# A DMA load schedule and one TensorE wait in a relative-position attention stage

## The chip, the cores and the metric

The kernel runs on one core of one Trainium2 chip. The metric is the device time of one execution in microseconds (us); lower is better. TensorE is PE in the profile (PEld its weight loads), VectorE DVE, ScalarE ACT, GpSimd POOL, SyncE SP.

## The reference, cut to what matters

One layer on 16 sequences of 512 positions and 128 features: a layer norm, then the sum of the input, an attention with relative positions, and a second attention with a mixture of experts behind it. The change is inside the first attention alone, which has 16 heads of 8 features:

```python
q, k, v = proj(Wq, bq), proj(Wk, bk), proj(Wv, bv)          # (B, H, S, 8)
idx = jnp.clip(pos[None, :] - pos[:, None], -20, 20) + 20    # 41 distances
attn1 = jnp.einsum('bhqd,bhkd->bhqk', q, k)
attn2 = jnp.einsum('bhqd,qkd->bhqk', q, rel_k[idx])
attn = jax.nn.softmax((attn1 + attn2) / scale, axis=-1)
w1 = jnp.einsum('bhqk,bhkd->bhqd', attn, v)
w2 = jnp.einsum('bhqk,qkd->bhqd', attn, rel_v[idx])
out = (w1 + w2).transpose(0, 2, 1, 3).reshape(B, S, E) @ Wo.T + bo
```

## The kernel before

The program is three stages in a row: `attend` (the attention above, up to about 1480 us of the profile), `mix` and `experts`. Only `attend` changes.

`attend` handles one sequence after the other; a sequence is called a row (b, 0 to 15). A row is 16 units (u, 0 to 15); a unit is 128 queries of 4 heads. The 128 queries of tile t = u // 4 are taken in blocks of 32. In each unit PE writes the scores of two pairs of blocks (L469), DVE adds the relative part in a window (L644) and takes the maximum over each row of scores (L679), ACT takes the exponentials (L818), PE transposes the exponentials of the unit before into one of two banks of PSUM (L481), ACT and DVE copy them out in turn (L792 the even ones, L661 the odd ones), and PE multiplies the transposed ones of three units before by V (L502). The two transposing banks, `pt0` and `pt1`, are shared by everything that is not a score or a product with V: a list of jobs gives each job the next bank in turn, and `bank_free` makes PE wait until the job that had the bank last is copied out.

Beside this, the projections of the row after the next are made (`prep`). In units 10, 11, 14 and 15 PE makes the products `qr` of q with the table of distances, two jobs for the two halves of the heads, one on partitions 0 to 63 and one on 64 to 127 (L451). The jobs of `qr` come right behind the four transposes of their unit, so the first has the bank that ACT empties (L792), the second the one that DVE empties (L661). ACT copies both out (L737, L738).

q, k and kl (k with another bias) of a row are cut into three bf16 parts each, stored in DRAM (`scr_parts`) a row or two ahead, and read back for the next row by 18 DMAs in `load_qk` (L272). They stand in the list `STACK`: for each of q, k and kl, and for each half of the partitions, one DMA of three slots (24 rows of 8 KB), one of two slots (16 rows) and one of one slot (8 rows). `SPREAD[u]` says how many of the 18 are issued in unit u of the row before. PE waits for all 18 at unit 0 of the next row, ahead of its first scores (L554).

SP issues all the DMAs of the stage, in one order that the code fixes; an instruction waits for its semaphore and everything behind it waits too. Within a unit SP first issues stores of `prep`, then in units 2, 6, 10, 14 `load_win` (four reads into `a_raw`, L290), in units 1, 5, 9, 13 `read_features` (four reads `a_left`, L302, and four `a_feat`, L308, of exponentials that were stored earlier), then the share of `load_qk`, and at last, when ACT has the exponentials of the unit, their two stores `scr_probs` (L391). `read_features` first waits (L296) until the stores of the last full tile have landed: in unit 13 those up to unit 11.

Of the kernel before, what the change touches and what calls it, by code (L numbers as in the profile page):

```python
# [94 lines left out]
def jobs_before(b, job, bank=None):  # L95

    def count(jobs):
        return sum(bank is None or JOBS.index(x) % 2 == bank for x in jobs)

    earlier = JOBS[:JOBS.index(job)]  # L100
    return sum(count(OF_ROW[n]) for n in range(-LEAD, b)) + count([x for x in earlier if x in OF_ROW[b]])


def bank_of(job):
    return JOBS.index(job) % 2
# [8 lines left out]
def attend(nc, w, scr):  # L114
# [11 lines left out]
    with ExitStack() as ctx:  # L126
# [57 lines left out]
        ident_in = sem("ident_in")  # L184

        STACK = [(n, par, group) for n in range(3) for par in range(2) for group in range(PARTS)]
        SPREAD = [0, 0, 0, 2, 2, 2, 2, 2, 2, 1, 2, 2, 1, 0, 0, 0]
        QK_IN = 16 * len(STACK)
        left_in, win_left, win_band, win_ok = sem("left_in"), sem("win_left"), sem("win_band"), sem("win_ok")
        qk_in, win_in = [sem(f"qk_in{s}") for s in range(2)], sem("win_in")  # L190
# [20 lines left out]
        def need(eng, sm, b, per_row, c):  # L211

            value = b * per_row + c
            if not (isinstance(value, int) and value <= 0):
                eng.wait_ge(sm, value)
# [5 lines left out]
        def bank_free(eng, b, job):  # L221

            need(eng, pt_ev[bank_of(job)], jobs_before(b, job, bank_of(job)), 1, 0)

        def job_read(eng, b, job):

            need(eng, pt_ev[bank_of(job)], jobs_before(b, job, bank_of(job)), 1, 1)
# [17 lines left out]
        def _(sp):  # L245
# [18 lines left out]
            def load_qk(b, s, chosen):  # L264

                for n, par, group in chosen:

                    slots = [slot for slot in range(SLOTS) if Q_PART[slot] == group]
                    part, step = (group, 0) if n == 0 else (0, P * S)
                    rows_in = scr["parts"][b, n, part, par * HALF:(par + 1) * HALF]  # L270
                    at = par * HALF + slots[0] * HD
                    sp.dma_start((Q, K, KL)[n][s][at:at + len(slots) * HD].rearrange("p g q -> p (g q)"),  # L272
                                 bass.AP(rows_in.tensor, rows_in.offset, [[step, len(slots)], [G * S, HD], [1, G * S]])
                                 ).then_inc(qk_in[s], 16)
# [75 lines left out]
            def row(b, s, m, first=False, tail=False, lead=False):  # L350
                last = isinstance(b, int) and b == B - 1
                for u in range(12 if tail else UNITS):
# [19 lines left out]
                    if not tail and not last:  # L372
                        done = sum(SPREAD[:u])
                        load_qk(b + 1, 1 - s, STACK[done:done + SPREAD[u]])
                    if not first and u == 3:
# [44 lines left out]
        def _(pe):  # L420
# [4 lines left out]
            def prep(b, u):  # L425
                n = b + LEAD
                if n >= B:
                    return
                for job in PREP:
                    if job[0] != u:  # L430
                        continue
                    bank = b_pt[bank_of(job)][:, 0]
                    bank_free(pe, b, job)
                    if job[1] == "xt":
                        pe.wait_ge(xn_ok, n + 1)
                        for t in range(NT):
                            ins = nc.tensor.transpose(bank[:, t * P:(t + 1) * P], X[:, t, :], ident[:])
                    elif job[1] in ("q", "k"):
                        job_read(pe, b, (3, "xt", 0))
                        ins = nc.tensor.matmul(bank, (wq if job[1] == "q" else wk)[:], XNT[:], start=True, stop=True)  # L440
                    elif job[1] == "v":
                        for t in range(NT):
                            ins = nc.tensor.matmul(bank[:, t * P:(t + 1) * P], XNT[:, t * P:(t + 1) * P], wv[:],
                                                   start=True, stop=True)
                    else:
                        job_read(pe, b, (5, "q", 0))
                        if job[2] == 0:
                            bank_free(pe, b, (u, "qr", 1))
                        t, hf = (10, 11, 14, 15).index(u), job[2]
                        rows_of = slice(hf * HALF, hf * HALF + HALF)  # L450
                        ins = nc.tensor.matmul(bank[:, 0:G * FAR], T[0][rows_of, t * P:(t + 1) * P],  # L451
                                               relx[rows_of, hf::2, :], start=True, stop=True)
                    ins.then_inc(pt_ps, 1)
# [92 lines left out]
            def row(b, s, m, first=False, tail=False, lead=False):  # L546
                if lead:
                    for u in range(UNITS):
                        prep(b, u)
                    pe.wait_ge(const_ok, N_CONST_OK)  # L550
                    return
                for u in range(10 if tail else UNITS):
                    if u == 0 and not tail:
                        pe.wait_ge(qk_in[s], m * QK_IN + QK_IN)  # L554
                    for pair in ((0, 1), (2, 3)):
                        if not tail:
                            scores(b, u, pair, s)
                        if pair[0]:
                            if u > 2 and not tail:
                                attended(b, u - 3, s)  # L560
                                if first and u == 3:

                                    warm_up(nc, b_w[:, 0, 0:P], ident[:], WARM)
                            elif u < 3 and not first:
                                attended(b - 1, u + UNITS - 3, 1 - s)
                        for j in pair:
                            if (u and not tail) or (u == 0 and not first):
                                transpose(b, u, j)
                    if u % 4 == 1 and not (first if u < 8 else tail):
                        weigh(b, u)  # L570
                    if u % 4 == 0 and not (first if u < 8 else tail):
                        features(b, u)
                    if u == 9 and not first:
                        project(b)
                    prep(b, u)

            for u in range(UNITS):
                prep(-LEAD, u)
# [1120 lines left out]
def program(nc, a, out):  # L1699
    scr = {  # L1700
        "y": nc.dram_tensor("scr_y", (B, P, NT, E), F32, kind="Internal").ap(),
        "xn": nc.dram_tensor("scr_xn", (B, P, NT, E), F32, kind="Internal").ap(),
        "x1": nc.dram_tensor("scr_x1", (B, P, NT, E), F32, kind="Internal").ap(),
        "v": nc.dram_tensor("scr_v", (B, P, NT, E), F32, kind="Internal").ap(),
        "parts": nc.dram_tensor("scr_parts", (B, 3, PARTS, P, S), BF16, kind="Internal").ap(),
        "qr": nc.dram_tensor("scr_qr", (B * NT + 1, P, H * FAR), F32, kind="Internal").ap(),
        "qr0": nc.dram_tensor("scr_qr0", (B, QBLK, NT * NJ, NQB, NJ), F32, kind="Internal").ap(),
    }
    scr["probs"] = nc.dram_tensor("scr_probs", (2 * (MARGIN + P * H * WIN),), F32, kind="Internal").ap()
    attend(nc, a, scr)  # L1710
    mix(nc, a, scr)
    experts(nc, a, scr, out)
# [57 lines left out]
```

## Time and profile before

| | us |
|---|---|
| median of 3 executions | 2470.07 |
| lowest and highest | 2466.72, 2471.77 |
| the profiled execution | 2466.72 |
| its span | 2464.9 |
| end of `attend` in it | about 1480 |

| engine | busy us | share of the span |
|---|---|---|
| PE | 2128.0 | 86% |
| DVE | 1864.7 | 76% |
| ACT | 1619.9 | 66% |
| POOL | 1030.4 | 42% |

The span is the time between the first and the last instruction of the profiled execution, 1.8 us less than its own time. Busy shares are means over three stages of different kind. An "idle before" time is what an engine stood still ahead of an instruction, with what ended it.

### The profile page before, as it was taken

What the parts mean: (1) busy time and instruction counts of PE and PEld (TensorE: products, weight loads), DVE (VectorE), ACT (ScalarE), POOL (GpSimd) and SP (SyncE); (2) the same over time, 40 slices, a digit from 0 to 9 for tenths busy, and PEclk for the clock granted to TensorE, in tenths of its full rate; (3) what the DMA queues carried; (4) which work ended last, traced back from release to release, by engine and by line L of the source; (5) the groups of instructions that cost most, each with busy time, mean ns of one, the idle gap of its engine ahead of it and who ended that gap; (6) DMA issues with size and microseconds to landing.
All of it is one profiled execution on the core that took longest, in us unless ns stands there. A gap on an engine that the chain in (4) does not pass through costs nothing. (4 is left out here: it accounts for less than half of the span.)

```text
span 2464.9 us, 77225 instructions
## 1 busy us (share of the span) xinstructions
PE 2128.0 (86%) x27816; PEld 1444.4 (59%) x27816; DVE 1864.7 (76%) x4151; ACT 1619.9 (66%) x4178; POOL 1030.4 (42%) x1270
## 2 busy tenths in 40 slices
PE   3388888888888888888888888599999978999999
PEld 1266566666666666666666666356666645666665
DVE  1388888888888888888888889367676756877777
ACT  2288888888888888888888878367777752323222
POOL 4246655655656656556655554200000003333332
PEclk7699999999999999999999999789999998999999
DMA  3355655555655655555555554200100110010110
GB/s 101 104 123 130 149 137 120 148 134 121 149 130 127 147 136 129 140 134 128 144 134 125 136 119 83 46 23 26 39 26 26 38 61 26 30 35 26 32 32 18
DMA packets 571232, 228.63 MB, mean 93 GB/s; under 512 B 465590, under 2 KB 543030, under 8 KB 566326
## 3 DMA queue, kind: packets, MB, share of 16 engines
q1 hardware_dynamic: 570934, 224.63, 36.8%
q8 instruction: 191, 3.13, 0.5%
q14 instruction: 107, 0.88, 0.1%
HBM read 129.61 MB, written 94.90 MB: 91 GB/s over the span
## 5 line engine op out<-in xcount | busy, mean ns | idle before, releaser
L818 ACT ACTIVATE a_probs<-a_bank_s,a_neg_max 128x512 f32<-128x512 f32 x1024 | 695.0, 685 | 134.0 <-DVE a_neg_max L679 131.0
L679 DVE TENSOR_REDUCE a_neg_max<-a_bank_s 128x2 f32<-128x1024 f32 x512 | 627.1, 1225 | 55.6 <-DVE a_bank_s L644 1.9
L481 PE MATMUL a_bank_pt<-a_ident,a_probs 128*128 128x128 f32 x4096 | 588.2, 284 | 64.8 <-ACT a_feat_t L830 42.9
L481 PEld LDWEIGHTS a_bank_pt<-a_ident,a_probs 128*128 128x128 f32 x4096 | 444.1, 143 | 201.0 <-issue 67.5
L792 ACT ACTIVATE a_probs_t<-a_bank_pt 128x512 f32<-128x512 f32 x512 | 306.0, 598 | 138.7 <-PE a_bank_pt L481 136.9
L661 DVE COPY a_probs_t<-a_bank_pt 128x512 f32<-128x512 f32 x512 | 349.7, 683 | 26.9 <-PE a_bank_pt L481 21.9
L502 PE MATMUL a_bank_o<-a_probs_t,a_v 128*32 128x128 f32 x8192 | 285.4, 281 | 1.4 <-issue 0.2
L644 DVE TENSOR_TENSOR a_bank_s<-a_bank_s,a_win 128x144 f32<-128x144 f32 (+2 forms) x640 | 161.3, 271 | 148.2 <-PE a_bank_s L469 145.3
L1537 ACT ACTIVATE e_gate<-e_bank_g 128x512 f32<-128x512 f32 x144 | 85.9, 597 | 273.9 <-PE e_bank_g L1476 273.9
L502 PEld LDWEIGHTS a_bank_o<-a_probs_t,a_v 128*32 128x32 f32 x8192 | 215.0, 112 | 58.1 <-issue 39.6
L937 POOL TENSOR_TENSOR a_win<-a_raw,a_band 128x1152 f32<-128x1152 f32 x64 | 168.9, 2639 | 105.2 <-issue 73.8
L1484 PEld LDWEIGHTS e_bank_y<-e_w,e_hid 128*128 128x128 f32 x1152 | 149.4, 192 | 95.2 <-issue 56.5
L818 ACT ACTIVATION_READ_ACCUMULATOR a_probs<-a_bank_s,a_neg_max 128x1 f32 x1024 | 203.7, 199 | 0.0
L1226 DVE TENSOR_REDUCE m_neg_max<-m_bank_s 128x2 f32<-128x1024 f32 x128 | 156.7, 1225 | 60.3 <-PE m_bank_s L1190 53.1
L1323 ACT ACTIVATE m_probs<-m_bank_s,m_neg_max 128x512 f32<-128x512 f32 x256 | 173.5, 683 | 13.4 <-DVE m_neg_max L1226 5.0
L469 PE MATMUL a_bank_s<-a_kl,a_q 48*32 48x204 bf16 (+14 forms) x3840 | 156.1, 275 | 20.3 <-ACT a_probs L818 20.0
L1199 PEld LDWEIGHTS m_bank_pt<-m_ident,m_probs 128*128 128x128 f32 x1024 | 112.4, 143 | 99.0 <-issue 82.7
L1289 POOL TENSOR_TENSOR m_rms<-m_rms,m_pows 128x4 f32<-128x4 f32 x16 | 16.1, 1008 | 368.8 <-DVE m_rms L1239 368.8
L1484 PE MATMUL e_bank_y<-e_w,e_hid 128*128 128x128 f32 x1152 | 156.0, 279 | 16.0 <-DVE e_hid L1646 16.0
L469 PE MATMUL a_bank_s<-a_k,a_q 48*32 48x512 bf16 (+15 forms) x4096 | 166.0, 289 | 0.0
L451 PE MATMUL a_bank_pt<-a_relx,a_t 64*128 64x320 f32 x256 | 62.1, 503 | 112.0 <-DVE a_probs_t L661 64.8
L1561 DVE SCALAR_TENSOR_TENSOR e_y<-e_bank_y,e_comb,e_y 128x128 f32<-128x128 f32 x512 | 143.9, 344 | 12.2
(163 smaller groups left out, 3489.7 us busy)
## 6 DMA issues: line engine op xcount, KB each, us to landing
scr_probs<-a_probs SPq DMA_DIRECT2D x512, 72.0 KB, 2.4
a_raw<-scr_qr SPq DMA_DIRECT2D x256, 96.0 KB
scr_qr<-a_qr SPq DMA_DIRECT2D x64, 320.0 KB, 3.6
a_feat<-scr_probs SPq DMA_DIRECT2D x256, 78.0 KB, 2.4
scr_parts<-a_sp SPq DMA_DIRECT2D x144, 128.0 KB, 2.4
a_left<-scr_probs SPq DMA_DIRECT2D x256, 64.0 KB, 2.5
a_q<-scr_parts SPq DMA_DIRECT2D x32, 192.0 KB
a_k<-scr_parts SPq DMA_DIRECT2D x32, 192.0 KB
```

What stands on the lines that cost most here:

```text
L469: ins = nc.tensor.matmul(b_s[g * QBLK:(g + 1) * QBLK, p, a:z], Q[s][par:par + ROWS, half, at:at + QBLK], keys[s][par:par + ROWS, half, a:z ...
L481: ins = nc.tensor.transpose(b_pt[bank_of(job)][:, 0, t * P:(t + 1) * P], probs[(u - 1) % 4][:, j, MAX_REL + t * P:MAX_REL + (t + 1) * P], ...
L502: ins = nc.tensor.matmul(out, V[s][:, V_SLOTS.index((edge, kt)), j, hh * 24:hh * 24 + 32], blocks[:, :, :, kt * P + j * QBLK:kt * P + (j + ...
L644: ins = nc.vector.tensor_tensor(near, near, bass.AP(own.tensor, own.offset, [own.ap[0], [step, n], [1, z - a]]), ALU.add)
L661: nc.vector.tensor_copy(probs_t[(u - 1) // 2 % 2][:, spot(u - 1, PLACES[j]), :], b_pt[bank_of(job)][:, 0, :]).then_inc(pt_ev[bank_of(job)], 1)
L679: nc.vector.tensor_reduce(neg_max[:, 2 * pair:2 * pair + 2], b_s[:, 2 * pair:2 * pair + 2, :], AX.X, ALU.max, negate=True).then_inc(max_ok, 1)
L792: nc.scalar.activation(probs_t[(u - 1) // 2 % 2][:, spot(u - 1, PLACES[j]), :], b_pt[bank_of(job)][:, 0, :], ACT.Copy).then_inc(pt_ev[bank ...
L818: nc.scalar.activation(probs[u % 4][:, j, MAX_REL:MAX_REL + S], b_s[:, j, :], ACT.Exp, bias=neg_max[:, j:j + 1], accum_out=sums[:, t, PLAC ...
L937: nc.gpsimd.tensor_tensor(win[t % 2][:], over, band[:].rearrange("p (o h c) -> p o h c", o=1, h=1) .to_broadcast([P, NQB, NJ, WIN]), ALU.m ...
L1226: nc.vector.tensor_reduce(neg_max[:, 2 * pair:2 * pair + 2], b_s[:, 2 * pair:2 * pair + 2, :], AX.X, ALU.max, negate=True).then_inc(max_ok, 1)
L1323: nc.scalar.activation(probs[:, j, :], b_s[:, j, :], ACT.Exp, bias=neg_max[:, j:j + 1], accum_out=sums[s][:, u, j:j + 1]).then_inc(exp_ok, 1)
L1484: ins = nc.tensor.matmul(b_y[k][:, t * P:(t + 1) * P], hid[k][:, t * P:(t + 1) * P], w2[:, e, :], start=True, stop=True)
```

## The change

One wait goes, and the 18 loads of q, k and kl are issued in other units:

```diff
-        SPREAD = [0, 0, 0, 2, 2, 2, 2, 2, 2, 1, 2, 2, 1, 0, 0, 0]
+        SPREAD = [0, 0, 0, 2, 1, 1, 2, 2, 1, 1, 2, 1, 2, 2, 1, 0]
...
                     else:
                         job_read(pe, b, (5, "q", 0))
-                        if job[2] == 0:
-                            bank_free(pe, b, (u, "qr", 1))
                         t, hf = (10, 11, 14, 15).index(u), job[2]
```

The wait that goes stood ahead of the first of two `qr` products and was for the bank of the second. On PE, around the `qr` products of unit 10 of a row, the program of before has these rows; `a_s_pt_ev1` and `a_s_pt_ev0` are the semaphores that say that bank 1 and bank 0 are copied out:

```order
L481 MATMUL a_bank_pt<-a_ident,a_probs 128x128 [waits a_s_exp_ok,a_s_pt_ev0]
L481 MATMUL a_bank_pt<-a_ident,a_probs 128x128 x3
L451 MATMUL a_bank_pt<-a_relx,a_t 128x320 [waits a_s_pt_ev0,a_s_pt_ev1]
L451 MATMUL a_bank_pt<-a_relx,a_t 128x320 [waits a_s_pt_ev1,a_s_pt_ev0]
L469 MATMUL a_bank_s<-a_kl,a_q 32x236 [waits a_s_exp_ok]
```

and that of the change these:

```order
L479 MATMUL a_bank_pt<-a_ident,a_probs 128x128 [waits a_s_exp_ok,a_s_pt_ev0]
L479 MATMUL a_bank_pt<-a_ident,a_probs 128x128 x3
L449 MATMUL a_bank_pt<-a_relx,a_t 128x320 [waits a_s_pt_ev1]
L449 MATMUL a_bank_pt<-a_relx,a_t 128x320 [waits a_s_pt_ev1,a_s_pt_ev0]
L467 MATMUL a_bank_s<-a_kl,a_q 32x236 [waits a_s_exp_ok]
```

The order is the same (lines below the cut have moved up by two); the first product has lost its wait for the other bank.

On SP, from the end of unit 11 to the end of unit 14 of a row, before:

```order
L272 DMA a_kl<-scr_parts 24x1x4096
L272 DMA a_kl<-scr_parts 16x1x4096
L391 DMA scr_probs<-a_probs 128x2x72 x2
L250 DMA a_x<-in_x 128x4x128
L339 DMA scr_qr<-a_qr 128x640
L272 DMA a_kl<-scr_parts 8x4096
L391 DMA scr_probs<-a_probs 128x2x72 x2
L302 DMA a_left<-scr_probs 32x16x32 x4
L308 DMA a_feat<-scr_probs 32x16x39 x4
L391 DMA scr_probs<-a_probs 128x2x72 x2
L290 DMA a_raw<-scr_qr 32x4x192 x4
L391 DMA scr_probs<-a_probs 128x2x72 x2
```

and with the change:

```order
L272 DMA a_kl<-scr_parts 24x1x4096
L391 DMA scr_probs<-a_probs 128x2x72 x2
L250 DMA a_x<-in_x 128x4x128
L339 DMA scr_qr<-a_qr 128x640
L272 DMA a_kl<-scr_parts 16x1x4096
L272 DMA a_kl<-scr_parts 8x4096
L391 DMA scr_probs<-a_probs 128x2x72 x2
L302 DMA a_left<-scr_probs 32x16x32 x4
L308 DMA a_feat<-scr_probs 32x16x39 x4
L272 DMA a_kl<-scr_parts 24x1x4096
L272 DMA a_kl<-scr_parts 16x1x4096
L391 DMA scr_probs<-a_probs 128x2x72 x2
```

followed by the four reads `a_raw`, the last load (`a_kl`, 8 rows) and the stores of unit 14. Of the 18 loads, five now stand behind the stores of unit 11 (before: one), three of them behind the eight reads of unit 13, and of these the last behind the four reads of unit 14. The moves earlier in the row are of the same kind: unit 4 issues one load for two, unit 5 one for two, unit 8 one for two.

## Rows read from the trace of the kernel before

**Rows 1.** Busy time by stretch, with granted clock and DMA share; most of the attention.

```profile
core 0: us, PE busy (x) PEld busy (x) DVE busy (x) ACT busy (x) POOL busy (x), PEclk, DMA share, GB/s
200.00:1385.00 1185.00, 1022.28 (x17563) 732.89 (x17562) 998.23 (x2068) 963.64 (x2473) 686.73 (x941) 0.98 0.56 135
```

**Rows 2.** Line L451 on PE: idle time before it, us and times, by releaser.

```profile
  DVE a_probs_t L661: 64.8, 56
```

**Rows 3.** Timeline, unit 10 of a row: start us, us, what, idle before.

```profile
800.03 0.59 ACT L792 ACTIVATE a_probs_t<-a_bank_pt 128x512 f32<-128x512 f32 x1
800.73 0.68 DVE L661 COPY a_probs_t<-a_bank_pt 128x512 f32<-128x512 f32 x1
...
801.55 0.90 PE L451 MATMUL a_bank_pt<-a_relx,a_t 64*128 64x320 f32 x4 [1.42 <-DVE a_probs_t L661]
...
802.36 0.18 ACT L737 ACTIVATE a_qr_first<-a_bank_pt 128x8 f32<-128x8 f32 x1
802.38 0.32 PE L469 MATMUL a_bank_s<-a_kl,a_q 48*32 48x236 bf16 x8
...
802.87 0.32 DVE L644 TENSOR_TENSOR a_bank_s<-a_bank_s,a_win 128x144 f32<-128x144 f32 x1 [1.46 <-PE a_bank_s L469]
802.92 1.09 PE L481 MATMUL a_bank_pt<-a_ident,a_probs 128*128 128x128 f32 x8
...
807.40 0.90 PE L451 MATMUL a_bank_pt<-a_relx,a_t 64*128 64x320 f32 x4 [1.01 <-DVE a_probs_t L661]
```

**Rows 4.** The row before it: PE timeline of the same place, and the clock.

```profile
709.33 0.90 PE L451 MATMUL a_bank_pt<-a_relx,a_t 64*128 64x320 f32 x4 [1.42 <-DVE a_probs_t L661]
...
716.54 0.90 PE L451 MATMUL a_bank_pt<-a_relx,a_t 64*128 64x320 f32 x4 [0.88 <-DVE a_probs_t L661]
```

**Rows 5.** Busy time by stretch around that `qr` product.

```profile
707.20:710.60 3.40, 1.95 (x27) 1.03 (x25) 1.88 (x3) 3.11 (x12) 0.23 (x1) 1.00 0.60 92
710.60:714.00 3.40, 3.30 (x40) 2.51 (x44) 2.73 (x5) 2.39 (x8) 3.01 (x7) 0.51 0.71 131
```

**Rows 6.** DMA issues of the same row, units 11 to 14: start us, us, what.

```profile
720.37 1.40 SPq L272 DMA_DIRECT2D a_kl<-scr_parts  x2
...
722.30 1.05 SPq L391 DMA_DIRECT2D scr_probs<-a_probs  x2
...
724.30 3.68 SPq L339 DMA_DIRECT2D scr_qr<-a_qr  x1
728.03 0.33 SPq L272 DMA_DIRECT2D a_kl<-scr_parts  x1
728.51 0.92 SPq L391 DMA_DIRECT2D scr_probs<-a_probs  x2
732.34 1.93 SPq L302 DMA_DIRECT2D a_left<-scr_probs  x4
734.31 2.08 SPq L308 DMA_DIRECT2D a_feat<-scr_probs  x4
736.43 1.00 SPq L391 DMA_DIRECT2D scr_probs<-a_probs  x2
737.55 2.72 SPq L290 DMA_DIRECT2D a_raw<-scr_qr  x4
```

**Rows 7.** The first scores of the next row on PE.

```profile
741.11 0.20 PE L469 MATMUL a_bank_s<-a_kl,a_q 48*32 48x44 bf16 x4
```

**Rows 8.** What SP waited for from 200 to 1385 us: us, times, longest.

```profile
SPq L296 <- DMA scr_probs<-a_probs: 103.8, 30, 6.2
```

**Rows 9.** Busy time by stretch: with few other transfers, and under the reads of unit 13.

```profile
702.00:705.00 3.00, 3.00 (x41) 2.67 (x40) 2.11 (x9) 2.60 (x7) 1.45 (x5) 1.00 0.14 50
733.50:738.00 4.50, 3.50 (x76) 2.37 (x76) 2.93 (x7) 3.98 (x12) 1.85 (x2) 1.00 0.89 145
```

**Rows 10.** DMA issues of one of the loads, 640 to 1385 us: count, size.

```profile
a_kl<-scr_parts SPq DMA_DIRECT2D x16, 192.0 KB
```

## The prediction, made before the changed kernel ran

> **What bounds the kernel now.** I first read the busy time by stretch, since the change touches only the attention. There PE, DVE and ACT are busy 86, 84 and 81% of the time [rows 1]: no engine is the bound. A row of 16 units takes about 92 us (PE's `qr` of unit 10 stands at 709.33 and at 801.55 in two rows that follow each other, [rows 3, 4]), and its length is set by a ring of hand-overs between the three. So a wait counts only where the others have no slack at the same place, and what all three need at once counts in full. Next I read the two places that the change touches: the idle time before the `qr` products, and the order and times of SP's DMA issues with what SP waits for.
>
> **The wait that goes.** PE stood still 64.8 us in 56 places before `qr`, each time until DVE had copied its bank [rows 2]; that is 14 rows of four. At one place [rows 3] ACT's copy ends at 800.62 and DVE's at 801.41; both products start at 801.55 and PE's next work, the scores, at 802.38, so the pair takes 0.83 us. With the change the first starts at about 800.76 (the 0.14 us from DVE's end to PE's start, put behind ACT's), the second at 801.55. One product alone isn't in the trace: it lasts at least half of 0.83, 0.42, and at most all of it. I take 0.55, nearer to the half since the two follow each other on one engine. The scores then come 0.28 us sooner (0 to 0.41). DVE, which stood still 1.46 us for them, gets it all. But PE's next transposes at 802.92 wait for ACT's copies of `qr`, and ACT began these at 802.36, when its own exponentials were done, not when PE was: there nothing is gained. I count 0.5 us a row for the four places together (0 to 1.6, four times the 0.41), 7 us in all if nothing else is late.
>
> **The clock.** In one row the same product is followed by a stretch in which PE's granted clock is 0.51, half of 2.4 GHz, for 3.4 us; before it PE was busy 1.95 us of 3.40 [rows 5]. From unit 10 to 11 this row takes 7.21 us (709.33 to 716.54, [rows 4]), the next, without it, 5.85 (801.55 to 807.40, [rows 3]). One such stretch costs 1.36 us. The mean clock of 0.98 over 1185 us [rows 1] stands for a loss of 18 to 30 us of full clock (0.975 to 0.985), or 1.7 us each: 10 to 17 stretches, nearly one a row. I take 11. The first product, started sooner, fills part of the idle time ahead of it and may keep the clock up: 0 to 15 us (11 x 1.36) to be won, and as much to be lost again if PE is made idle elsewhere.
>
> **The loads that move.** Here I looked at whether the 18 loads are spread widely over the DMA engines, because a store issued right behind two of them (722.30, [rows 6]) is still out at 732.34, when SP's wait for it ends: 9 us. SP lost 103.8 us in 30 such waits [rows 8]. From 702 to 705 us, while SP stood in one, the DMA engines were busy 0.14 of their time at 50 GB/s [rows 9]. That is 2.2 of 16 engines at 22 GB/s each. So a few engines work through a queue of loads, and every store, which has a part on each engine, lands behind it. A load of 192 KB in 24 rows [rows 10] on three engines is 64 KB on each: 2.9 us. The one of 16 rows I take at the same 2.9 us on two of the same engines, the one of 8 rows at next to nothing.
>
> The Trainium skill has the rule for this (DMA: Bandwidth & Descriptors, "Why a DMA increments its semaphore by 16 and not by 1"): a hardware-issued DMA uses as many engines as divide the slowest dimension of both sides, and always the lowest-numbered ones. By it the loads of three and of two slots always meet on the first two engines and the load of 8 rows runs on eight. If loads took other engines in turn, the moved ones would not queue behind each other and the late load below would be gone. The 2.2 busy engines fit the rule; which ones they are, no row shows.
>
> Twelve of the 18 loads are such slices, 12 x 2.9 = 35 us of a 92 us row on the first engine. Now the row of [rows 6], worked again with the change, from the stores of unit 11. They have one slice less right ahead of them, so they land at 732.3 - 2.9 = 729.4, and the wait of unit 13 ends there (the 3.68 us issue at 724.30 lies before it and is covered). The eight reads take SP 4.05 us (732.34 to 736.39): 733.5. Then come the two loads that are new in this place, 1.4 us as at 720.37: 734.9. Their data starts some 1.3 us later, so two slices end at 742.1 at the earliest. On the engine, though, they stand behind the 128 KB load of unit 12 (2.9 us from about 730.5, with `a_x` and `scr_qr` ahead of it: 733.5) and behind the eight reads, which kept all engines busy 0.89 of 4.5 us [rows 9], 4.0 us: 737.5. Two slices more: 743.4, and the light last load with them, since SP issues it by 739.1 (stores 1.0, `a_raw` 2.7, the load 0.4). PE needs all 18 at 741.11 [rows 7], about 743.5 is 2.4 us late. The bounds: 742.1 less slack elsewhere, so nothing or 1 us; and slices that take 4 us when `a_raw` and stores run beside them, three of them from 733.5 on, 3.3 us more: 5.7 us late.
>
> Behind this wait on PE stand the first scores of the row; DVE, ACT and the transposes all wait for them, so it counts in full. It also swallows what the `qr` places give: SP's chain from unit 9 on doesn't run at PE's pace, and a row can't start sooner than its loads land. There are 15 row starts that wait for such loads: 15 x 2.4 = 36 us (0 to 86).
>
> A wait of over 2 us at the row start is longer than the idle time ahead of the half-clock stretch in [rows 5]. I count one new stretch in every second row, 15 x 0.5 x 1.36 = 10 us (0 to 20). The present ones at `qr` don't lower the sum, as the loads' landing doesn't depend on them.
>
> Sum: 2466.7 (the profiled execution, 1.8 us over its span) + 36 + 10 = 2513. The profiled execution was the lowest of three, 3.4 us under the median of 2470.1; I forecast 2514.
>
> **Rivals.** *The loads land in time (faster).* If a slice is 2.4 us rather than 2.9, or SP's issue of `scr_qr` no longer stalls for 3.68 us and the whole chain gains on that, the last data is there before 741. Then the `qr` places give 7 us and the clock up to 15: 2466.7 - 7 = 2460 down to 2445, middle 2453. For it: from 732.34 on SP issues without a stall [rows 6], 8.8 us before the need, so before the change the queue has drained in good time. Against it: five loads, four of them slices, now come behind the point where one light one stood, and only one slice less ahead of it. *The queue is worse (slower still).* Slices of 4 us under the reads of unit 13, 5 us a row and a half-clock stretch in each: 2466.7 + 15 x 6.4 = 2563. It decides if the first engine also holds the row's first reads back, so that the next row's features come late. *Nothing that can be measured.* The loads are late by less than 0.5 us a row, and `qr` pays it back: 2467 to 2474.
>
> **How the numbers follow.** Late loads as worked out: 0.60. Worse queue: 0.12. In time: 0.21. A wash: 0.07. The likeliest alone has 2480 to 2550. With a fifth left out on both ends, half of the faster case and most of the worse one, the range is 2455 to 2552. A difference under 0.2% (5 us) can't be told from none here. Faster by more: 0.20; slower by more: 0.73; within it 0.07.
>
> **What would show it.** PE's first scores of a row (L467 there) have an idle time of 2 to 3 us before them, put down to a DMA or to nothing the profile sees, 15 times; rows of 94 to 97 us; granted clock low behind the row start. SP's wait ahead of `a_left` in unit 13 is shorter than before. The two `qr` products start about 0.8 us apart, and the idle time put down to DVE ahead of them shrinks. If the row start shows no wait at all, the engine queue was read wrong and the prediction with it; if it shows one and rows are still short, the `qr` and clock terms were too small.

## The result, and the profile after

| | before | changed |
|---|---|---|
| median, us | 2470.81 (4 runs, 2466.72 to 2471.77) | 2532.58 (4 runs, 2526.67 to 2538.84) |
| ratio, 95% interval | 1 | 1.0238 (1.0206 to 1.0268) |
| profiled execution, us | 2466.72 | 2522.24 |
| its span, us | 2464.9 | 2520.4 |
| last PE work of the attention, us | 1573.3 | 1624.1 |

The change makes the kernel 59 us slower (2.38% of 2470; the ratio comes from runs of both kernels on the same chips, and the medians of the table lie 62 us apart). The forecast was 2514 us with a range of 2455 to 2552; the measured time lies in it, 19 us above the forecast. One figure ahead of the prediction was wrong: the attention ends at 1573.3 us, not at about 1480; its last full row begins at 1468.44. Nothing was worked out from it. Of the 55.5 us between the two spans 50.8 arise in the attention.

The waits of the changed kernel over its whole span (us in total, times, longest) have a line that the kernel before doesn't have:

```profile
PE a_bank_s L467 <- DMA a_kl<-scr_parts: 45.9, 15, 5.9
```

L467 are the scores (L469 before). PE waits at each of the 15 row starts for a load of kl, 3.06 us on average. Busy time by stretch, over the stretch of [rows 1] (us, busy us of PE, PEld, DVE, ACT and POOL, granted clock, DMA share, GB/s):

```profile
200.00:1385.00 1185.00, 1033.54 (x16958) 726.10 (x16957) 966.32 (x1997) 924.72 (x2383) 665.53 (x910) 0.96 0.54 130
```

PE has done fewer instructions than before (16,958 for 17,563) and yet been busy longer, 1033.5 us for 1022.3. The lower clock, 0.96 instead of 0.98, is one part of that; the other is that the two `qr` products, which lay over each other for 0.90 us [rows 3], now keep PE busy for 1.58 us a place (below). The kernel with the loads alone changed (experiment 1) has the clock of 0.96 too, does 16,898 instructions and is busy for 1003.4 us only. DVE and ACT have done less too: 3.4% and 3.6% fewer instructions in the same time. The row start that answers to [rows 6] and [rows 7] has this timeline, SP's issues and PE (start us, us, what, idle before):

```profile
740.70 3.71 SPq L302 DMA_DIRECT2D a_left<-scr_probs  x4
744.45 2.12 SPq L308 DMA_DIRECT2D a_feat<-scr_probs  x4
746.62 1.41 SPq L272 DMA_DIRECT2D a_kl<-scr_parts  x2
...
749.12 1.81 SPq L290 DMA_DIRECT2D a_raw<-scr_qr  x4
...
750.98 0.57 SPq L272 DMA_DIRECT2D a_kl<-scr_parts  x1
...
757.44 0.22 PE L467 MATMUL a_bank_s<-a_kl,a_q 48*32 48x44 bf16 x4 [2.13 <-DMA a_kl<-scr_parts]
757.45 0.12 PEld L467 LDWEIGHTS a_bank_s<-a_k,a_q 48*32 48x32 bf16 x8
757.46 0.61 PE L467 MATMUL a_bank_s<-a_k,a_q 48*32 48x512 bf16 x8
758.00 1.57 PEld L479 LDWEIGHTS a_bank_pt<-a_ident,a_probs 128*128 128x128 f32 x8 [0.42 <-issue]
758.00 1.97 PE L479 MATMUL a_bank_pt<-a_ident,a_probs 128*128 128x128 f32 x8
```

The two slices are issued from 746.62 and the last, light load at 750.98; the scores start at 757.44, 5.9 us after that last load's issue is over (751.55). Behind the wait the same eight transposes take 1.97 us that take 1.09 at full clock [rows 3]. The clock of the five microseconds from there on:

```profile
758.00:763.00 5.00, 5.00 (x67) 3.77 (x60) 3.74 (x6) 2.05 (x5) 3.95 (x3) 0.50 0.04 14
```

It is at 1.2 GHz with PE busy throughout, after a wait of 2.13 us. And unit 10 of a row in the changed kernel, which answers to [rows 3]:

```profile
247.92 0.59 ACT L790 ACTIVATE a_probs_t<-a_bank_pt 128x512 f32<-128x512 f32 x1
...
248.56 1.58 PE L449 MATMUL a_bank_pt<-a_relx,a_t 64*128 64x320 f32 x4 [0.55 <-ACT a_probs_t L790]
248.61 0.68 DVE L659 COPY a_probs_t<-a_bank_pt 128x512 f32<-128x512 f32 x1
...
249.34 0.29 PEld L449 LDWEIGHTS a_bank_pt<-a_relx,a_t 64*128 64x128 f32 x2 [0.49 <-DVE a_probs_t L659]
...
250.08 0.32 PE L467 MATMUL a_bank_s<-a_kl,a_q 48*32 48x236 bf16 x8
...
250.62 1.09 PE L479 MATMUL a_bank_pt<-a_ident,a_probs 128*128 128x128 f32 x8
```

The first `qr` product starts when ACT's copy ends, the second 0.78 us later when DVE's ends (249.29). The wait is gone as it should be: PE's idle time before L449 (L451 before the change) for ACT and DVE is

```profile
  ACT a_probs_t L790: 51.9, 112
  DVE a_probs_t L659: 24.9, 56
```

76.8 us together; before, it was 64.8 for DVE [rows 2] and 76.5 for ACT, 141.3. That these 64 us brought nothing has to be explained; some 38 of them (56 x 0.68) are no saving at all, since PE now spends 0.68 us more a place on the same two products.

### The profile page after: what moved, and what is told of

Read it like the earlier page. It is cut to its first block and busy times, and to the rows that moved or that the text cites. A ratio compares the mean times of both kernels' runs of the same rounds, so it can differ in the third digit from the quotient of the medians.

```text
span 2520.4 us, 77225 instructions
## 1 busy us (share of the span) xinstructions
PE 2192.5 (87%) x27816; PEld 1473.3 (58%) x27816; DVE 1866.2 (74%) x4151; ACT 1614.9 (64%) x4178; POOL 1032.2 (41%) x1270
## 5 line engine op out<-in xcount | busy, mean ns | idle before, releaser
L479 PE MATMUL a_bank_pt<-a_ident,a_probs 128*128 128x128 f32 x4096 | 597.9, 288 | 63.3 <-ACT a_feat_t L828 41.6
L479 PEld LDWEIGHTS a_bank_pt<-a_ident,a_probs 128*128 128x128 f32 x4096 | 452.3, 144 | 201.4 <-issue 74.5
L500 PE MATMUL a_bank_o<-a_probs_t,a_v 128*32 128x128 f32 x8192 | 294.5, 287 | 1.2 <-issue 0.2
L500 PEld LDWEIGHTS a_bank_o<-a_probs_t,a_v 128*32 128x32 f32 x8192 | 221.4, 115 | 61.8 <-issue 42.1
L467 PE MATMUL a_bank_s<-a_kl,a_q 48*32 48x204 bf16 (+14 forms) x3840 | 156.4, 275 | 65.3 <-DMA a_kl<-scr_parts 45.9
L467 PE MATMUL a_bank_s<-a_k,a_q 48*32 48x512 bf16 (+15 forms) x4096 | 171.1, 299 | 0.0
L467 PEld LDWEIGHTS a_bank_s<-a_kl,a_q 48*32 48x32 bf16 x3840 | 59.5, 89 | 186.4 <-issue 172.7
L449 PE MATMUL a_bank_pt<-a_relx,a_t 64*128 64x320 f32 x256 | 101.3, 510 | 62.0 <-ACT a_qr L736 36.5
```

What stands on the lines that cost most here:

```text
L467: ins = nc.tensor.matmul(b_s[g * QBLK:(g + 1) * QBLK, p, a:z], Q[s][par:par + ROWS, half, at:at + QBLK], keys[s][par:par + ROWS, half, a:z ...
L479: ins = nc.tensor.transpose(b_pt[bank_of(job)][:, 0, t * P:(t + 1) * P], probs[(u - 1) % 4][:, j, MAX_REL + t * P:MAX_REL + (t + 1) * P], ...
L500: ins = nc.tensor.matmul(out, V[s][:, V_SLOTS.index((edge, kt)), j, hh * 24:hh * 24 + 32], blocks[:, :, :, kt * P + j * QBLK:kt * P + (j + ...
```

## The experiments

The theory: (A) the loads land late, because loads on few DMA engines queue behind each other, and this makes up all of the loss; the wait at `qr` is worth a little and is swallowed. Rivals: the wait's removal itself costs; the half clock makes the loss; (B), formed on the way: it is not the queue but the point of issue. Each ratio is to runs of the kernel before on the same chip, and differences in us are worked out from the ratios, times 2470; differences of the medians are up to 5 us larger or smaller.

**1. The two halves of the change apart.** Only the table, and only the wait:

```diff
# the loads only
-        SPREAD = [0, 0, 0, 2, 2, 2, 2, 2, 2, 1, 2, 2, 1, 0, 0, 0]
+        SPREAD = [0, 0, 0, 2, 1, 1, 2, 2, 1, 1, 2, 1, 2, 2, 1, 0]
# the wait only
-                        if job[2] == 0:
-                            bank_free(pe, b, (u, "qr", 1))
```

> The loads are issued as in the change, the wait ahead of the first qr product stays. Theory (the loads land late at each row start, and the removed wait is worth next to nothing): slower than before by 50 to 65 us, ratio 1.020 to 1.027, with PE idle 2 to 3 us before the first scores of a row, 15 times. Rival (the two qr products, which no longer run beside each other and take 1.5 us for 0.83, cost the time by themselves or by the clock): near before, within 10 us.

> Only the wait ahead of the first qr product is taken away; the loads are issued as before. Theory: a place of two qr products gives 0.1 us (the pair ends 0.09 us sooner after DVE's copy, as in the trace of the change), 56 places, and the clock as before: 2 to 8 us faster, ratio 0.997 to 0.999. If the first product also keeps the clock up, 15 to 20 us faster, ratio 0.993. Rival (the lost overlap of the two products costs): slower by 5 us or more.

Measured: the loads only 2533.65 us, ratio 1.0240 (1.0207 to 1.0273); the wait only 2452.67 us, 0.9929 (0.9916 to 0.9943). The waits of the kernel with the loads only:

```profile
PE a_bank_s L469 <- DMA a_kl<-scr_parts: 47.9, 14, 12.0
```

So the loads alone lose the 59 us of the whole change, and the wait alone gains 17. Where the loads are late the gain of 17 us is gone, to within the 11 us or so that the two intervals leave together: a row can't start before its data. Busy time of the wait-only kernel in the stretch of [rows 1]:

```profile
200.00:1385.00 1185.00, 1058.86 (x17800) 745.37 (x17790) 1011.07 (x2093) 970.88 (x2506) 697.68 (x954) 0.99 0.57 137
```

The starts of the first scores behind the `qr` products of units 10, 11, 14 and 15 divide a row in four; those behind unit 15's are the first scores of the next row, so the third part ends with the row start and the fourth lies behind it. In the traces the parts, worked out from these starts, are (us; in brackets a part with a half-clock stretch in it):

| | 10 to 11 | 11 to 14 | 14 to the row start | row start to 10 | sum without half clock |
|---|---|---|---|---|---|
| before | 5.85 (7.22) | 17.83 | 5.90 | 61.27 | 90.85 |
| wait only | 5.66 (7.08) | 17.64 | 5.71 | 61.02 | 90.03 |
| changed | 5.66 (7.07) | 17.64 | 8.65 (mean) | 63.03 (mean) | |

Each place gives 0.19 us or a little more, 0.82 a row, 11.5 us in 14 rows. Of 14 rows compared, 11 had a half-clock stretch behind a `qr` place before and 5 with the wait gone; six fewer at 1.37 us are 8 us. Together 19.7, and the runs differ by 17 (14 to 21). The changed kernel has these shorter parts too, and 3 half-clock stretches there in 14 rows; its third part has the wait in it, 6.3 to 11.6 us.

**2. The same bytes without loads on few engines.** The changed kernel, each load cut by slot, so that 36 DMAs of 8 rows (64 KB each) take the place of 18 with 24, 16 or 8 rows:

```diff
+                    for k, slot in enumerate(slots):
+                        rows_in = scr["parts"][b, n, part + (k if step else 0), par * HALF:(par + 1) * HALF]
+                        at = par * HALF + slot * HD
+                        sp.dma_start((Q, K, KL)[n][s][at:at + HD].rearrange("p g q -> p (g q)"),
+                                     bass.AP(rows_in.tensor, rows_in.offset, [[G * S, HD], [1, G * S]])
+                                     ).then_inc(qk_in[s], 16)
```

> The changed kernel, but each load of three or two slots is cut into one DMA per slot of 8 rows (36 DMAs of 64 KB for 18), in the same places. Theory (the loads are late because those of three and two slots run on three and two DMA engines, 64 KB on each): a DMA of 8 rows spreads over eight engines, 2.9 us become 0.4 us, the loads land before the row start and no wait is left there: ratio 0.99 to 1.003 to before. Rival (the loads are late because SP issues them late, or the DMA engines as a whole are full): SP has 18 issues more, some 8 us a row, so slower than the change, ratio 1.03 or more.

Measured: 2442.35 us, 0.9880 (0.9862 to 0.9898). That is 88 us less than the uncut kernel with the same order. No row start waits for a DMA any more, and SP's own wait for the stores of `scr_probs`, 103.8 us in 30 times in the kernel before [rows 8], is (200 to 1385 us)

```profile
SPq L297 <- DMA scr_probs<-a_probs: 0.4, 1, 0.4
```

In the uncut changed kernel it is 66.4 us, also in 30 times. So the stores landed late because these loads were long on few engines: the same bytes in the same places of the order, in pieces of 8 rows, delay them no more. The expectation was 0.99 to 1.003; the kernel is faster than that. The rule of the Trainium skill that the prediction used (DMA: Bandwidth & Descriptors, "Why a DMA increments its semaphore by 16 and not by 1": the largest number up to 16 that divides the slowest dimension of both sides, on the lowest-numbered engines) would put a load of 24 rows, cut in three, on three engines, one of 16 rows, cut in two, on two, and one of 8 rows on eight. The traces agree: the semaphore that counts the loads is written 96 times a row before the cut and 324 times after it. With one write at each issue and one for each engine that has finished, 18 loads on 3, 2 and 8 engines give 6 x 4 + 6 x 3 + 6 x 9 = 96, and 36 loads on 8 engines give 36 x 9 = 324. The numbers of the engines no run shows; that the light load meets the slices on two of them is shown in experiment 4.

**3. The cut alone, and with the wait gone.** The same cut in the kernel before (with its order of loads), once with the wait at `qr` and once without:

> Before, with each load of three or two slots cut into one DMA per slot of 8 rows (36 for 18), the wait ahead of qr kept. Theory (before, the loads landed some 6 us ahead of the need and no engine waited for them or for what stands behind them on the DMA engines, but POOL's feature work): 0.997 to 1.001, nothing gained for PE. Rival (the full first DMA engines cost time in before too, and this is what made the version of the change with 36 loads 10 us faster than the removed wait alone): ratio 0.992 to 0.996.

> The loads stay in the units of the kernel before, the wait at qr goes, and each load is cut by slot into DMAs of 8 rows (36 instead of 18). Apart, the wait gave 17 us and the cutting 10 to 17 us, of which the profile showed some 10 in the lead-in to the first row. Theory A (the two gains are at different places): they add, 2472 - 17 - 10 = 2445 us, ratio 0.987 to 0.992, and the lead-in is 9 to 10 us shorter. Rival (what the wait gives is taken back by SP, which has 18 more issues a row, some 6 us of its time): no better than the wait's removal alone, 2452 us. With the changed order of the loads the cut kernel took 2442; if the order matters nothing once no load sits on few engines, this one lies within 5 us of that.

Measured: cut only 2454.69 us, 0.9927 (0.9901 to 0.9953); cut and wait gone 2432.75 us, 0.9855 (0.9837 to 0.9874), better than every other kernel here, 36 us under the kernel before and 95 under the changed one. The cut alone was expected to give nothing (0.997 to 1.001); its rival was right. The two gains add (18 and 17.5 us), so they are at different places (theory A of that expectation), and the rival that SP's 18 more issues a row eat the gain falls. Against the cut kernel with the order of the change it is 6 us faster, and the two intervals just overlap: the order of the change costs little once the loads are cut, but that it costs nothing isn't shown. But the cut does nothing in the steady rows: with the cut alone a row takes 92.1 us on average, as long as before (92.0), although SP's wait is gone there too (4.3 us in 4). The gain that the trace shows lies ahead of the first row, where all 18 loads of row 0 are issued at once. First scores of row 0 before:

```profile
97.84 0.22 PE L469 MATMUL a_bank_s<-a_kl,a_q 48*32 48x44 bf16 x4
```

and with cut and wait gone:

```profile
81.09 0.23 PE L468 MATMUL a_bank_s<-a_kl,a_q 48*32 48x44 bf16 x4
```

In the others it is 96.17 us (wait only), 90.18 (cut only) and 87.40 (cut, order of the change). What SP waits for in the first 120 us, before and in the best kernel:

```profile
SPq L286 <- DMA scr_qr<-a_ident: 19.6, 1, 19.6
```

```profile
SPq L287 <- DMA scr_qr<-a_ident: 6.6, 1, 6.6
```

A small store issued behind the 18 loads holds SP for 19.6 us before and for 6.6 to 14.6 us in the three cut kernels. Why these three differ by 8 us among themselves stays open, and part of the 17 us that the best kernel starts earlier is that. Nor does the trace show all of the cut's gain: its profiled execution was 2459.45 us, 7 us under that of before, where the medians are 18 apart.

**4. Which of the moved loads is late.** Six kernels with the wait at `qr` kept and only the table changed. Units 0 to 10 are listed where they differ from before; "light" is the last load of the 18, of 8 rows.

```diff
-        SPREAD = [0, 0, 0, 2, 2, 2, 2, 2, 2, 1, 2, 2, 1, 0, 0, 0]
+        SPREAD = [0, 0, 0, 2, 1, 1, 2, 2, 1, 1, 2, 3, 3, 0, 0, 0]  # all by unit 12
+        SPREAD = [0, 0, 0, 2, 2, 2, 2, 2, 2, 1, 2, 2, 0, 1, 0, 0]  # light in 13
+        SPREAD = [0, 0, 0, 2, 2, 2, 2, 2, 2, 1, 2, 0, 0, 3, 0, 0]  # three in 13, none in 11, 12
+        SPREAD = [0, 0, 0, 2, 1, 1, 2, 2, 1, 1, 2, 1, 2, 3, 0, 0]  # the change's, light in 13
+        SPREAD = [0, 0, 0, 2, 2, 2, 2, 2, 2, 1, 2, 2, 0, 0, 1, 0]  # light in 14
+        SPREAD = [0, 0, 0, 2, 2, 2, 2, 2, 2, 1, 2, 0, 0, 2, 1, 0]  # two in 13, light in 14
```

All by unit 12:

> Loads as in the change up to unit 11, then 3 in unit 11 and 3 in unit 12 and none later: all stand ahead of the reads of unit 13. SPREAD is 0,0,0,2,1,1,2,2,1,1,2,3,3,0,0,0; the wait ahead of qr stays. Theory (it is the loads behind the stores of unit 11 that count, by their slices on the first engine): four slices queue there from about 722 to 734, the landing is near 737 of 741, so no wait at the row start: ratio 0.999 to 1.004. Rival (the total of the loads, wherever they stand after unit 5, fills the first engine to the row's end): still 1 to 2 us late a row, ratio 1.006 to 1.015.

Light in 14:

> Before, with one thing moved: the last load (8 rows, kl) from unit 12 to unit 14, as in the change. SPREAD is 0,0,0,2,2,2,2,2,2,1,2,2,0,0,1,0. Theory (a load of 8 rows runs on eight engines and is light, and nothing heavy stands ahead of it): it is issued by 740 or sooner and lands about 2 us later, near PE's need at 741: 0 to 1 us late a row, ratio 1.000 to 1.007. Rival (it is the last load's late issue, not the slices on a few engines, that makes the changed kernel slow): as slow as the change, ratio 1.015 to 1.027.

Two in 13, light in 14, none in 11 and 12:

> Before, with the last three loads moved behind the reads of unit 13, as in the change, and all the others left: SPREAD is 0,0,0,2,2,2,2,2,2,1,2,0,0,2,1,0. Theory (the two loads of unit 13 are two slices on the same engines, behind the reads): the first engine has one slice less ahead of the reads than in the change, so the wait at the row start is 2.9 us shorter or so, 0 to 1.5 us a row: ratio 1.002 to 1.015. Rival (whatever is issued in unit 13 or later is late by itself): as the change, 1.020 or more.

The change's order, light in 13:

> The order of the loads is that of the change up to unit 12; the last load of 8 rows is issued in unit 13, behind the two slices and ahead of the four reads of unit 14, instead of behind those reads. The wait at qr stays. Theory A (the queue on the first engines: the two slices of unit 13 land too late): the lateness at the row start stays near the 3 us of the change, since the slices are where they were, and the time is 2515 to 2535 us. Theory B (the issue of the last load behind the four reads of unit 14 is what comes late; in the experiment that moved it alone this made two thirds of the loss): the slices are issued some 5 us before the need and land in time in most rows; the lateness falls to under 1 us a row and the time is 2472 to 2490 us. If it comes between, both share.

Light in 13:

> The kernel before with its last load (8 rows) moved from unit 12 to unit 13 only, behind the eight reads and ahead of the four of unit 14. In unit 14 the same move cost 37 us. Theory B (what cost there is the issue behind the reads of unit 14, about 3 us before the need): in unit 13 SP issues it 5 us or so before the need, it lands in time, and the time is that of the kernel before within 8 us, with no or hardly any wait for it at the row start. Rival (the eight reads of unit 13 keep all engines so full that what stands behind them is late anyway): 2485 to 2510 us, and the wait stays at 1 to 2 us a row.

Three in 13, none in 11 and 12:

> All that the change issues from unit 13 on (two slices of 24 and 16 rows and the light load) is issued in unit 13, and nothing in units 11 and 12, so that the first engines are empty when these come. The other loads stand as before. With slices in units 11 and 12 as well it was 2501 us and 21 us of wait in 8 row starts. Theory A (the queue is what is left over from units 11 and 12): without it two slices of 2.9 us, issued some 7 us before the need, land in time in nearly every row, 2470 to 2482 us. Rival (two slices behind eight reads are too much by themselves, whatever is ahead): as with the queue, 2495 to 2510 us.

Measured (the PE wait is that of the profiled execution, for kl at the row start):

| | us | ratio, 95% interval | against before | PE's wait for kl |
|---|---|---|---|---|
| all by unit 12 | 2473.02 | 1.0015 (1.0005 to 1.0025) | +4 | 6.2 us, 1 row |
| light in 13 | 2475.10 | 1.0027 (1.0013 to 1.0040) | +7 | 7.7 us, 1 row |
| three in 13, none in 11, 12 | 2483.59 | 1.0056 (1.0034 to 1.0078) | +14 | 12.5 us, 5 rows |
| the change's, light in 13 | 2500.64 | 1.0130 (1.0098 to 1.0162) | +32 | 21.4 us, 8 rows |
| light in 14 | 2513.22 | 1.0151 (1.0126 to 1.0177) | +37 | 32.1 us, 12 rows |
| two in 13, light in 14, none in 11, 12 | 2511.81 | 1.0163 (1.0140 to 1.0185) | +40 | 25.3 us, 11 rows |
| the change's (loads only) | 2533.65 | 1.0240 (1.0207 to 1.0273) | +59 | 47.9 us, 14 rows |

The table can be read in pairs. Moving only the light load from unit 13 to 14 costs 30 us (37 less 7), 26 (40 less 14) or 27 (59 less 32), whatever stands ahead. Moving loads from units 4, 5 and 8 to units 11 and 12, ahead of the same three, costs 18 (32 less 14) or 19 us (59 less 40). The two slices in unit 13 by themselves cost 7 (14 less 7) or 3 (40 less 37). Behind the eight reads instead of ahead of them the light load costs 7 or less. So the 59 us are 7 + 7 + 18 + 27, the first to some 3 us and the others, as differences of two measured kernels, to 6, 10 and 11; in each pair the same move costs about the same. The place of the light load makes about half of the loss and the queue from units 11 and 12 about a third. The 32 us for "the change's, light in 13" lie between what A and what B gave for it, "three in 13" (2483.59 us) is just outside the 2470 to 2482 of theory A, "light in 14" is what its rival gave (1.015 to 1.027), and "two in 13, light in 14" is just above the 1.002 to 1.015 of its theory.

How the light load comes to be late where no slices stand near it is seen in the timeline of "light in 14", SP and PE:

```profile
751.60 2.75 SPq L290 DMA_DIRECT2D a_raw<-scr_qr  x4
...
754.39 0.33 SPq L272 DMA_DIRECT2D a_kl<-scr_parts  x1
...
757.37 0.23 PE L469 MATMUL a_bank_s<-a_kl,a_q 48*32 48x44 bf16 x4 [2.04 <-DMA a_kl<-scr_parts]
```

SP comes to it at 754.39, behind the four reads of unit 14, and PE uses it 3.0 us after that. PE had been ready 2.04 us earlier, so the issue came 1.0 us ahead of the need where 3.0 are wanted. The semaphore in the trace says when each of the eight engines has finished its share: here from 757.03 to 757.23, and at all row starts the last one 2.7 to 3.1 us after the issue.

In the changed kernel the same load is late in another way. At the row start shown above it is issued at 750.98, 4.3 us ahead of the need at 755.31. Behind it thirteen shares finish, three and two of the slices and eight of its own: eleven by 755.41, the last two only at 756.90 and 757.31, and PE starts at 757.44. The last two packets of 8 KB in the trace start at 756.17 and 756.59, where the one before them starts at 754.64. By their place these are the two shares of the light load that stand on the engines of the slices, behind these and the four reads of unit 14. Nearly all of this row's wait of 2.13 us is those two. So it is in all 15 row starts: the last share finishes 1.8 to 2.8 us after the last of the eleven others (in "light in 14" all eight finish within 0.1 to 0.6 us of each other), and 5.1 to 6.8 us after the issue, though in the 14 row starts before the last that issue comes 3.4 us ahead of the need on average (1.5 us in "light in 14"). Hence A and B are not two separate causes here: the light load's 27 us come from its late issue and from the queue that two of its eight engines still have.

**5. The clock's share.** The changed kernel with 12 products with the identity matrix, into a bank nobody reads, ahead of PE's wait for the loads in rows 1 to 15:

```diff
+                        need(pe, exp_ok, b, 4 * UNITS, 4 * (u - 1) + 2)
+                        if not first:
+                            warm_up(nc, b_s[:, 0, 0:P], ident[:], 12)
                         pe.wait_ge(qk_in[s], m * QK_IN + QK_IN)
```

> The changed kernel with 12 idle matmuls (identity by identity, 128 columns, some 2.8 us of PE work at the full clock) put between the last exponentials of the row before and the wait for the loads, in rows 1 to 15, so that PE works while it waits. The loads land as late as before. Theory (the late loads cost 2.8 us a row by themselves, and 1.4 to 1.7 us more a row since PE's clock falls behind the idle time): the clock stays up at the row start and 10 to 25 us of the 62 come back, ratio 1.014 to 1.020. Rival (the clock at the row start costs nothing, since DVE and ACT set the pace there too): nothing comes back or 5 to 15 us are added by the filling in rows whose wait is short, ratio 1.024 to 1.030.

Measured: 2524.11 us, 1.0213 (1.0187 to 1.0240), 6 us less than the changed kernel, which the intervals can't tell from none. Its waits, and its busy time in the usual stretch:

```profile
PE a_bank_s L467 <- DMA a_kl<-scr_parts: 23.6, 10, 6.7
```

```profile
200.00:1385.00 1185.00, 1053.61 (x17299) 750.07 (x17301) 967.25 (x2005) 927.26 (x2389) 666.83 (x911) 0.98 0.55 131
```

The expectation was 10 to 25 us back (1.014 to 1.020), and that missed. The clock is back at 0.98, and in 7 of 13 rows the long part behind the row start is back at 61.0 to 61.4 us (61.90 on average). But the part with the row start is never under 8.59 us (5.71 without a wait), because the added products take their time where the loads would have come sooner. So filling the idle time keeps the clock up, and it doesn't pay; it doesn't measure the clock's share by itself. The row parts come nearer to it: 63.03 less the mean of the same part before, 61.32, or with the wait only, 61.13, is 1.7 to 1.9 us a row, 26 to 29 us in 15 rows.

## Why the prediction was right, and where it was not

The direction, the mechanism named first (a few engines work through a queue of loads, PE stands at the row start for the last) and the range were right, and the number came near partly by luck, as two errors of its sum go against each other. Its steps:

- **PE waits at each of 15 row starts.** Shown: 45.9 us in 15 times. Predicted 2.4 us each, measured 3.06.
- **The row that was worked again.** PE was ready for the scores at 755.31 (757.44 less the wait of 2.13). SP's reads of unit 13 start 14.6 us ahead of that (740.70), where it was 8.8 before (732.34 to 741.11, [rows 6, 7]): 5.8 us earlier, not the 2.9 of one slice. The first four then stall, 3.71 us instead of 1.93, so that the slices are issued 8.7 us ahead of the need; 7.6 was predicted (733.5 to 741.11). SP's total wait there fell from 103.8 us [rows 8] to 66.4.
- **The light last load: this step failed.** The prediction has it issued by 739.1, landing with the two slices, at next to no cost. Its place in unit 14 is the largest of the four parts, 27 us in the change. A load of 8 rows is light for its engines, but even with no slices ahead of it 3 us passed from issue to use. With the slices and the reads of unit 14 ahead it was 5.9 us from the end of its issue to the scores: two of its eight shares stood in the queue of the slices' engines, and finished 2 us after all the rest. The prediction had this load on eight engines and the slices on the first of them, but gave it no place in that queue behind the reads.
- **The slices: mis-sized.** Worked out to 36 us and 10 of clock, 46; the change's order with the light load in 13 costs 32, clock included. So the sum came near because one term was 14 us too large and a missing one was worth 27; that is luck. Of the 32 the queue from units 11 and 12 makes 18. The 2.9 us for a slice was an estimate: most packets of 8 KB take 0.31 us in the traces, so the eight of a slice take 2.5 us, and more when others share the engine (0.39 us a packet on average). The prediction's picture of a few engines with a queue is borne out by this, by the cut loads and by the two late shares.
- **The wait at `qr`.** Predicted 0.28 us a place at DVE, but 0.5 a row as the transposes would gain nothing; measured 0.19 a place, passed on in full, 0.82 a row. The scores come 0.79 us after DVE's copy ends (249.29 to 250.08) where it was 0.97 (801.41 to 802.38, [rows 3]). The second product alone takes 0.74 us, inside the bounds (0.42 to 0.83), where I had taken 0.55. The transposes gained the same 0.18 (250.62 for 249.29, 1.33; before 802.92 for 801.41, 1.51): that ACT's own exponentials held them up was a misreading. 11.5 us for 7.
- **The clock at `qr`.** 0 to 15 us of gain were foreseen; with the wait alone it gave 8. In the changed kernel 3 rows in 14 have such a stretch, 8 fewer than before, 11 us at 1.37.
- **The clock at the row start: mis-sized.** One stretch in every second row at 1.36 us was predicted, 10 us. They stand behind 12 of 13 row starts and last longer than those at `qr` (758 to 763 us is all at 0.50), 1.7 to 1.9 us a row, 26 to 29 us. The 15 waits and this make 72 to 75 us; less the 11.5 and the 11 from `qr` it is 49 to 52, against the 50.8 by which the attention got longer.
- **That late loads swallow the gain.** By the medians it held: the loads only and the whole change took 2533.65 and 2532.58 us. By the two profiled executions alone (2537.59 and 2522.24) it could not be told.

The rows take 95.4 us on average, as forecast (94 to 97). The rival "in time" is what happens with the wait gone and the loads left (2452.67 for the 2453 worked out), the rival with a worse queue had half clock at nearly every row start right, but where it has 5 us of lateness a row the waits are 3.06.

## What to carry to other kernels

Before moving a DMA later, take two times from the trace: when its queue will reach the issue, and how long the transfer takes from issue to use even if it is small (here 3 us); a small load issued 1.5 us on average before it is needed cost 37 us here, as much as two large ones with a queue ahead of them (32). And a small load that spreads over many engines is as late as the fullest of them: look at what stands ahead on each. Look at how many engines a load really uses: cutting 24-row and 16-row loads into 8-row ones took SP's waits from 104 to 4 us and let the first row start 8 to 15 us sooner. A wait that is idle time on PE gives back only what its successor on the ring gains (0.82 of 4.6 us a row here), and nothing that could be measured where the loads set the pace.

## What I had not expected of the hardware

- Two `qr` products, on partitions 0 to 63 and 64 to 127, take 0.83 us when they start together and 0.74 us when one is alone: the two run almost entirely side by side. Starting the first one 0.78 us earlier therefore brought 0.18 us only.
- The half clock behind a row start lasts on while PE is busy all the time (5.00 of 5.00 us at 0.50), longer than the 3.4 us stretch at `qr` [rows 5], so one wait can cost more than its 1.36 us again.
- A load of 8 rows finishes on its eight engines within 0.1 to 0.6 us when nothing heavy stands ahead of it on them; when two of the eight have a queue, these finish about 2 us after the rest, and the load counts as landed only then.
- The waits at the 15 row starts of one execution are far from equal: from 0.6 us (6.27 less 5.71) to 5.9, although every row issues the same DMAs.
- With all loads in unit 12 or earlier, or with the light one in 13, one single row start in 15 still had a wait, of 6.2 and of 7.7 us. It is the last one in both (at 1470.16 and 1467.92). The row ahead of it no longer prepares another and is shorter, 82.6 us in the kernel before (1385.86 to 1468.44) where the others take 91 to 93, so PE comes for the same loads some 9 us sooner.
